# A language-model tower with attention and routed experts: the gate's VectorE chain moved to the steps with query/key pieces

**Profiler page.** How to read it: one execution, slowest core, us unless ns; L and a number is a source line. 1 busy time by engine, 2 the same in 40 slices (tenths; PEclk the granted TensorE clock), 3 DMA queues, 4 the chain that set the end, 5 groups by cost and what they waited for, 6 DMA issues and landing times. The chain is left out here.

```text
span 4399.4 us, 75673 instructions
## 1 busy us (share of the span) xinstructions
PE 4212.4 (96%) x27820; PEld 2149.4 (49%) x27820; DVE 3390.1 (77%) x6498; ACT 2957.3 (67%) x5554; POOL 1704.8 (39%) x1412
## 2 busy tenths in 40 slices
PE   6999999999999999999999999999994999999998
PEld 3333343333333333433333333334332899999997
DVE  7778888898989888898989898888971554555543
ACT  1777777878787777777787877777782444444443
POOL 2213333333434343333334342433213455555555
PEclk6899999999999999999999999999997999999999
DMA  3667433332433233333333332333221556555554
GB/s 72 160 169 178 84 60 72 51 70 43 67 48 61 42 61 57 59 52 52 60 46 66 46 62 41 61 59 57 42 39 42 95 107 108 105 108 97 105 111 65
DMA packets 268033, 327.55 MB, mean 74 GB/s; under 512 B 64528, under 2 KB 216848, under 8 KB 267664
## 3 DMA queue, kind: packets, MB, share of 16 engines
q1 hardware_dynamic: 202576, 256.98, 30.1%
q0 software_dynamic: 64512, 64.16, 10.5%
q10 hardware_dynamic: 576, 1.57, 0.3%
HBM read 94.01 MB, written 136.38 MB: 52 GB/s over the span
## 5 line engine op out<-in xcount | busy, mean ns | idle before, releaser
L709 DVE TENSOR_REDUCE half_max<-s_ps 128x1 f32<-128x512 f32 x4096 | 2594.9, 684 | 376.4 <-PE s_ps L859 365.8
L592 ACT ACTIVATE probs<-s_ps 128x512 f32<-128x512 f32 x4096 | 2216.5, 598 | 642.5 <-PE s_ps L866 619.9
L859 PE MATMUL s_ps<-k_stack,q_stack 48*128 48x512 f32 x4096 | 1579.5, 464 | 79.2 <-DVE half_max L709 60.3
L866 PE MATMUL s_ps<-q_stack,k_stack 50*128 50x512 f32 x4096 | 1560.9, 457 | 2.1 <-ACT probs L592 1.5
L866 PEld LDWEIGHTS s_ps<-q_stack,k_stack 50*128 50x128 f32 x4096 | 647.1, 187 | 1169.7 <-ACT probs L592 917.7
L892 PE MATMUL o_ps<-probs,v_sb 128*32 128x512 f32 (+1 forms) x10168 | 1168.6, 532 | 0.5 <-ACT probs L592 0.5
L859 PEld LDWEIGHTS s_ps<-k_stack,q_stack 48*128 48x128 f32 x4096 | 637.5, 189 | 178.0 <-DVE half_max L709 159.8
L999 POOL DMA_INDIRECT out_rows<-y,token_of x320 | 523.0, 1634 | 471.5 <-DVE y L1079 219.4
L441 POOL TENSOR_TENSOR qk_part<-qk_full,qk_part 128x512 fp32r<-128x512 f32 x128 | 163.6, 1278 | 1110.4 <-ACT qk_part L531 1110.4
L1044 ACT ACTIVATE hid_full<-hid_ps 128x512 f32<-128x512 f32 x320 | 191.6, 599 | 543.1 <-PE hid_ps L1119 543.1
L1131 PE MATMUL y_ps<-w,hid 128*128 128x256 f32 x3840 | 479.5, 285 | 0.0
(11 more groups left out here) (127 smaller groups left out, 2750.4 us busy)
## 6 DMA issues: line engine op xcount, KB each, us to landing
q_stack<-qk_part SPq DMA_DIRECT2D x384, 128.0 KB, 6.8
k_stack<-qk_part SPq DMA_DIRECT2D x372, 128.0 KB, 7.3
slot_rows<-empty SPq DMA_DIRECT2D x80, 516.0 KB, 6.3
rows<-slot_rows SPq DMA_DIRECT2D x80, 516.0 KB, 4.4
heads<-oT SPq DMA_DIRECT2D x512, 32.0 KB
inverse_wide<-inverse_sums SPq DMA_DIRECT2D x128, 128.0 KB
out_rows<-h SPq DMA_DIRECT2D x16, 1024.0 KB, 4.4
w_raw<-in_w SPq DMA_DIRECT2D x32, 512.0 KB, 6.2
```

Of the source, the lines that this page charges most:

```text
L592: act.activation(probs[(t // 2) % 2][:, 2 * hp + i, :], s2_ps[:, ((w * WIN + t) * 2 + i) % RING, :], ACT.Exp, scale=HD ** -0.5).then_inc(e ...
L709: dve.tensor_reduce(half_max[u % 2][:, at, step % 2:step % 2 + 1], s1_ps[:, (u * SC + step * 2 + i) % RING, :], AX.X, ALU.max).then_inc(s1 ...
L859: pe.matmul(s1_ps[:, block % RING, :], q_stack[gb][at:at + KQ, pair * N + n * P:pair * N + n * P + P], k_stack[gb][at:at + KQ, cols:cols + ...
L866: pe.matmul(s2_ps[:, block % RING, :], k_stack[g][at:at + KS, hp * N + mt * P:hp * N + mt * P + P], q_stack[g][at:at + KS, cols:cols + 512 ...
```

**Timings so far.**

| | us |
|---|---|
| median of three runs | 4411.28 (4409.05 to 4415.55) |
| the profiled execution, own time | 4401.15 |
| its span in the profile | 4399.4 |
| TensorE busy | 4212.4 (96%) |
| VectorE busy | 3390.1 (77%) |
| ScalarE busy | 2957.3 (67%) |
| GpSimd busy | 1704.8 (39%) |
| half maxima, 4,096 reductions | 2594.9 (684 ns each) |
| gate's reciprocal, 16 times | 15.2 (953 ns each) |
| sums' inverse, 128 times | 42.9 (335 ns each) |
| VectorE from step 86 to step 95, window with the chain at 1878 us | 17.36 |
| the same nine steps, window with the chain at 2886 us | 15.60 |

**Computes.**

```python
h = weight.T[tokens] + bias
h = h + attention(layernorm(h))       # 16 heads of 16, softmax over 1,024 keys
# routed experts: 16 experts, top 2, capacity 2,560 rows each
xf = layernorm(h).reshape(T, 256)
probs = sigmoid(xf @ gate_w.T)
top_vals, sel = top_k(probs, 2)
weights = top_vals / (top_vals.sum(-1, keepdims=True) + 1e-06)
ranks = cumsum(one_hot(sel)) at sel, minus 1      # place of a row within its expert
slot = where(ranks < capacity, sel * capacity + ranks, sentinel)
padded = zeros.at[slot].set(repeat(xf, 2))
out = gelu(padded @ w1) @ w2                      # by expert
h = h + (out[slot] * weights).sum over the 2
```

**Change tried.** The gate's pieces move from steps 82 and 84 to 84 and 90, so that the nine parts of the choice of experts stand in steps 92 to 100 instead of 86 to 94. The ranks' matmuls and the first scatter come two steps later, the sums' inverse and its store one step later. No operation is added or removed.

```diff
-GATE_AT, RANK_AT = (82, 84), 100
+GATE_AT, RANK_AT = (84, 90), 102
@@
-HEADS_AFTER, INVERT_AFTER, KEEP_AFTER, SPREAD_AFTER, DIVIDE_AFTER = 1, 4, 5, 7, 12
-SEND_AT = (106, 120)
+HEADS_AFTER, INVERT_AFTER, KEEP_AFTER, SPREAD_AFTER, DIVIDE_AFTER = 1, 5, 6, 7, 12
+SEND_AT = (108, 120)
```

**After the run.** Change in run time: -0.71%.

The changed kernel takes 4377.13 us (median of four runs, 4375.0 to 4383.28) against 4410.16 us before (four runs; three of them stood in the table ahead): a ratio of 0.9929, 95% interval 0.991 to 0.9948. So it is faster by 0.7%, 33 us; 44 us were forecast. The profiled executions differ by 26.1 us (span 4373.3 against 4399.4 us).

What follows compares the result with a forecast made beforehand. The prediction took VectorE and TensorE together to set the pipeline where the change acts. 39 us from the chain plus 5 us from the inverse made 44 us off 4410.16 us: 4368 us forecast, between 4348 and 4398 us.

Steps and rivals of the forecast that it cites:

- The terms of the chain: VectorE's chain of the gate: 11 windows save 3.2 us each and 3 save 1.4 us, 39 us in all.
- The reading of the slack: Query/key steps: about 9 x 0.48 us of VectorE slack meets the chain's 4.2 us, unevenly; 0.4 us charged per window.
- The sums' inverse: Near the start: one step later gives its transfer 1.5 us more; of 19.3 us of waits, 5 us return.
- The tail: After the last half maxima, up to the experts: should move with no cost, like ranks and scatter.
- The way to be slower that was named: Query/key steps: reciprocal starves TensorE, clock falls there, inverse collides with step 23's statistics; about 4425 us; slower 0.04.

**Why the forecast of faster was right, and its size a third too large.**

**The cause.** Before the change, step 86 of each window held on VectorE, beside its two half maxima, a row maximum, the inverse of the softmax sums and the first operations of the gate's chain (the nine parts that choose the experts), among them a reciprocal of 0.95 us. TensorE, which can be only three score blocks ahead, stood idle 0.93 and then 0.30 us, and at 11 of 14 places its granted clock fell to 0.50, the 1.2 GHz level, for 6.8 us in most of them. The change takes the chain out of that step. TensorE's longest idle time in the nine steps from 86 is now 0.16 us and no clock fall is left there: these steps take 13.47 us instead of 17.36 in the window looked at. With the moved chain and nothing else but the ranks and the first scatter, the sums' inverse standing where it was, the kernel took 4364.3 us, 0.9895 of the time before (0.9862 to 0.9927). With the chain moved by two steps only, its first four parts still in steps without query/key matmuls, it took 4365.5 us (0.9888, 0.9853 to 0.9923), and the falls were gone too. With the inverse alone taken out of step 86 the falls stayed, at 9 of 14 places. So the main cause is that the chain began in the full step 86, and the fall of the clock behind it; these runs show it. The falls are about half of it: windows that had none gained 1.5 us from the chain's move, most of those that had one 3.2 us or more. Not parted from the chain is the gate's second matmul piece, which moved in both runs; that TensorE waited for half maxima, and not for this piece, is read from the trace.

**The terms of the chain: right in their sum, not in their parts.** The forecast took 3.2 us for a window with a fall and 1.4 without, 39 us in all. With the inverse where it was, windows 2 to 14 saved 3.2 to 3.3 us eight times, 4.7 twice and 2.4 once where the clock had fallen, and 1.5 twice where it had not; that is 40.8 us together. The 1.4 us was an excess of 1.8 us in the old place less 0.4 us in the new one, and both were too small. In the windows without a fall, steps 86 to 91 went from 11.14 to 8.19 us, 2.95 us less, and steps 92 to 99 from 12.89 to 14.18 us, 1.29 us more; the steps around them lost 0.18 us. That the net of 1.48 us fits 1.4 so well is in part luck.

**The reading of the slack: only partly right.** The forecast argued that a step with query/key matmuls leaves VectorE 0.48 us free. Its own figures give less: 1.69 us of step less 1.27 us of half maxima is 0.42 us. And these steps did not hide the 4.2 us of chain: steps 92 to 99 took the 1.29 us more. With the chain two steps later only, windows 2 to 14 gave back 36.7 us of the 40.8. The rest, 0.3 us per window, is the most that the longer way into the query/key steps can be worth, and it was not measured apart from the gate's first piece and the ranks, which moved with it.

**The sums' inverse: the step that failed.** The forecast gave it 5 us back, since its DMA got one step more. Between 140 and 440 us VectorE waited 19.3 us for that DMA before the change, and 20.2 and 16.1 us in two traces after it; with the inverse alone a step later it waited 16.7 us. So 5 us back is not shown, and the start of the kernel, where it would have come, took 530.2 us up to window 2 in both. What the later inverse brought was a loss that the sum did not hold. The inverse is stored, spread and only then do twelve transfers leave that fill the query and key stacks for the next scores, all in SyncE's one queue. Storing it a step later sent them 1.7 us later in every window, the last of them landed 17.4 to 18.6 us after the begin of step 42 instead of 15.5 to 16.7, and TensorE waited 8.4 us in all at step 54, where it had waited 0.5. Steps 52 to 55 lost 6.8 us in windows 2 to 14. In window 15 the same wait, 1.86 us, brought the clock down and cost 3.9 us by step 59. Window 15 is sensitive to this for other reasons too: with the store in its old place and the chain two steps later, the spread left 1.3 us late there and TensorE waited 1.42 us, with no fall. With the inverse alone put back, the kernel took 4364.3 us instead of 4377.1, and the steps had their old length; its interval (0.9862 to 0.9927 of the time before) lies clear of that of the changed kernel's second measurement (0.993 to 0.9963). With the inverse late but its spread out of the queue's way, the wait at step 54 was gone as well, which shows that the queue's order is the link, not VectorE. That run cost 4431.8 us for another reason: the late spread starved the output projection, 51.5 us of idle time in TensorE.

**The tail: a small miss.** It was to cost nothing. From the last half maximum to the experts it took 123.8 instead of 120.9 us. The later gate is not shown to be the reason, and two runs speak against it: with the gate in its old place and the inverse alone late the tail took 123.3 us, and with the gate in its new place and the late spread 121.4 us. What it goes with is the time that the granted clock stood at 0.50 around the passage from the attention to the experts: 68.3 us with the tails of 120.9 and 121.4 us, 71.7 with 122.4 (the inverse put back), 78.5 with those from 123.3 to 123.9. Why the clock stood low for longer stays open.

**Where the forecast gain went.** 44 us were forecast and 33 us lie between the medians, but only 26.1 us between the two profiled executions, which alone can be taken apart. The gap of 17.9 us is made of 5 us that did not show with the inverse, 10.7 us lost from step 52 to step 59 in windows 2 to 15, 2.9 us in the tail, and 1.4 us for window 1, whose gain does not show in the scatter of the start, which makes 20.0; against it stand 2.8 us that the chain brought in windows 2 to 14 beyond the 38.0 us counted for them. Some 0.7 us is left over in small shifts. The start scatters by itself: the first two windows took 421.0 us in one execution of the changed kernel and 430.2 in another, while its windows 2 to 14 agreed within 1.2 us.

**The way to be slower that was named did not come.** It was that the gate's reciprocal would starve TensorE in the query/key steps and bring the clock down there, and that the inverse would collide with the statistics (layer norm sums on VectorE) of step 23. TensorE's longest idle time in the nine steps from 92 was 0.14 us, and the clock stayed at 1.00. The statistics with the inverse on top cost 0.10 us per window in steps 20 to 23.

**On the clock.** The Trainium skill, page "TensorE: Matmul & The Clock Gate", section "Part 1: The HAM clock gate", states two levels of this clock, 1.2 GHz when idle or cold and 2.4 GHz when busy. The traces agree: in all seven profiled executions every record of the granted clock reads 0.50 or 1.00, and a value between comes only where a stretch spans a change of level.

**What to carry to other kernels.**

Where a table fixes small work to steps, add up each engine's load step by step; the step in which several pieces meet may cost more than all the others. Here idle times of TensorE of 0.93 and 0.30 us went with a clock fall of 6.8 us in most windows, and moving one chain by two steps was enough to end them. Before any piece is made later, follow everything that stands behind it in its issuing engine's queue to its first use: here a store one step later, with the wait for its landing, made twelve unrelated transfers 1.7 us later. And measure small changes on stretches that repeat, by marks in the trace, when the start of the kernel scatters by more than the change is worth.

**What was not expected of the hardware.**

The idle time that goes with a clock fall was short, and did not always bring one. In a window with a fall TensorE was idle 0.93 us and then 0.30 us; in a window without one, before the change, its timeline reads the same:

```profile
2888.33 0.50 PE L859 MATMUL s_ps<-k_stack,q_stack 48*128 48x512 f32 x1 [0.93 <-DVE half_max L709]
...
2889.83 0.50 PE L859 MATMUL s_ps<-k_stack,q_stack 48*128 48x512 f32 x1 [0.30 <-DVE half_max L709]
```

The nine steps took 15.60 us there against 17.36 with the fall. With the inverse alone a step later the two idle times were 0.75 and 0.5 us, and again the clock fell in some windows and not in others. The same holds of longer single ones at step 54: in window 15 an idle time of 1.42 us brought no fall in one execution, while 1.49, 1.56 and 1.86 us did in three others. What decides stays open. With 0.33 us of idle time as the largest at the chain, no fall was seen at any of 14 places.

The first two windows, in which 80 transfers of 516 KB clear the slots beside everything else, took between 412.7 and 434.6 us in the seven executions that were profiled, with no order by what was changed: 421.0 and 430.2 us for one and the same kernel. Between the two executions of that kernel, 9.2 of the 12.5 us of difference lie there.
